# First attention of a fused block: side work laid anew around sixteen heads, queries and keys made one batch nearer to use, scores kept negative

### What is the reference?

```python
qkv = x @ W_w.T + W_b                       # x is layernorm(L0_attn_x), (16, 256, 128)
q, k, v = (z.reshape(b, s, H, hd).transpose(0, 2, 1, 3) for z in jnp.split(qkv, 3, axis=-1))
attn = jnp.einsum('bhqd,bhkd->bhqk', q, k) / jnp.sqrt(jnp.float32(d))
attn = jnp.where(causal[None, None], -jnp.inf, attn) + rpb[rel_idx].transpose(2, 0, 1)[None]
o = jnp.einsum('bhqk,bhkd->bhqd', jax.nn.softmax(attn, axis=-1), v)
y = x + o.transpose(0, 2, 1, 3).reshape(b, s, d) @ proj_w.T + proj_b
return layernorm(y) * ln_g + ln_b
```

### What does the change do?

In the loop over groups the pieces of side work of PE, ACT and DVE get other places (g, x). Queries and keys are projected two batches ahead instead of three, and their third part is made in group 2 instead of group 0 of the same batch. Queries are scaled by -SCALE0, the bias is negated by four new DVE instructions before the first row maximum, the maximum becomes a minimum, and the exponentials take scale=-1.0. POOL's small multiply that made `neg_top` goes away, and ACT waits for DVE directly. POOL masks all four parts of the bias ahead of its first subtraction. Left out below are the removed `neg_top` and `minus_one` tiles and the names of semaphores.

```diff
...
@@ -733,7 +732,7 @@
...
         def _(pe):
-            pe.wait_ge(s["flags"], 7)
+            pe.wait_ge(s["flags"], 6)
             turn_x(pe, 0)
@@ -759,18 +758,18 @@
...
                         weigh(pe, n - 1)
+                    if (g, x) == (0, 2) and 0 < b < B - 2:
+                        project(pe, b + 2)
+                    if (g, x) == (1, 2) and b:
+                        turn_o(pe, b - 1)
+                    if (g, x) == (2, 2) and b:
+                        turn_on(pe, b - 1)
+                    if (g, x) == (3, 1) and b:
+                        project_o(pe, b - 1)
+                    if (g, x) == (3, 2) and b + 1 < B:
+                        values(pe, b + 1)
                 for part in GATED.get(n, ()):
                     gate(pe, part)
-                if g == 1 and b + 1 < B:
-                    values(pe, b + 1)
-                if g == 2 and b + 3 < B:
-                    project(pe, b + 3)
-                if g == 2 and b:
-                    turn_on(pe, b - 1)
-                if g == 3 and b:
-                    project_o(pe, b - 1)
-                if g == 1 and b:
-                    turn_o(pe, b - 1)
             weigh(pe, last - 1)
@@ -848,9 +847,9 @@
...
             x, r = EXP_FIRST, m % args
-            act.wait_ge(s["neg_ok"], m + 1)
+            act.wait_ge(s["max_ok"], 2 * QUAD * (m + 1))
             for t, arg in ((1, high[r]), (0, low[r])):
-                act.activation(arg[:, x, :], arg[:, x, :], ACT.Exp, bias=neg_top[r][:, t:t + 1]
+                act.activation(arg[:, x, :], arg[:, x, :], ACT.Exp, bias=top[r][:, t, x:x + 1], scale=-1.0
                                ).then_inc(s["exp_ok"], 1)
@@ -860,7 +859,7 @@
...
             else:
-                act.activation(prob[m % 2][x], p_t[n % 2][:, 0:S + P], ACT.Exp).then_inc(s["prob_ok"], 1)
+                act.activation(prob[m % 2][x], p_t[n % 2][:, 0:S + P], ACT.Exp, scale=-1.0).then_inc(s["prob_ok"], 1)
 
@@ -905,16 +904,16 @@
...
                         send_fill(act, fill_of(n - 1))
-                    if x == 0 and g == 2 and b + 1 < B:
+                    if (g, x) == (0, 2) and b:
+                        copy_o(act, b - 1)
+                    if (g, x) == (1, 0) and 0 < b < B - 2:
+                        first_part(act, b + 2)
+                    if (g, x) == (2, 1) and b + 2 < B:
+                        second_part(act, b + 2)
+                    if (g, x) == (2, 3) and b:
+                        copy_ot(act, b - 1)
+                    if (g, x) == (3, 3) and b + 1 < B:
                         read_v(act, b + 1)
-                    if x == 0 and g == 1 and b:
-                        copy_o(act, b - 1)
-                    if x == 0 and g == 3 and b:
-                        copy_ot(act, b - 1)
-                    if x == 1 and g == 3 and b + 3 < B:
-                        first_part(act, b + 3)
-                    if x == 1 and g == 0 and b + 2 < B:
-                        second_part(act, b + 2)
             copy_o(act, B - 1)
@@ -943,17 +942,22 @@
...
 
+        def negate_bias(dve, q):
+            dve.wait_ge(s["biased"], q + 1)
+            of = bias_q[:, QUAD * q:QUAD * (q + 1), :]
+            dve.tensor_scalar(of, of, -1.0, None, ALU.mult).then_inc(s["bias_ok"], 1)
+
         def row_max(dve, m, x):
...
             if x == 0 and m < quads:
-                dve.wait_ge(s["biased"], m + 1)
+                dve.wait_ge(s["bias_ok"], m + 1)
             dve.wait_ge(s["scored"], n + 1)
...
                 dve.tensor_tensor_reduce(out=out[:, x, :], in0=p_s[n % banks][:, cols], in1=bias_q[:, h, at],
-                                         scale=1.0, scalar=-3.0e38, op0=ALU.add, op1=ALU.max,
+                                         scale=1.0, scalar=3.0e38, op0=ALU.add, op1=ALU.min,
                                          accum_out=top[r][:, t, x:x + 1]).then_inc(s["max_ok"], 1)
@@ -1008,8 +1012,8 @@
...
             dve.wait_ge(s["w_in"], 16 * 3)
-            dve.tensor_scalar(R.w_qkv[:, 0:P], R.w_qkv[:, 0:P], SCALE0, None, ALU.mult).then_inc(s["w_ok"], 1)
-            dve.tensor_scalar(R.b_qk[:, 0:1], R.b_qk[:, 0:1], SCALE0, None, ALU.mult).then_inc(s["w_ok"], 1)
+            dve.tensor_scalar(R.w_qkv[:, 0:P], R.w_qkv[:, 0:P], -SCALE0, None, ALU.mult).then_inc(s["w_ok"], 1)
+            dve.tensor_scalar(R.b_qk[:, 0:1], R.b_qk[:, 0:1], -SCALE0, None, ALU.mult).then_inc(s["w_ok"], 1)
 
@@ -1132,14 +1136,17 @@
...
 
-        def finish(dve, b):
-            residual(dve, b)
-            measure(dve, b)
+        def settle(dve, b):
             aggregate(dve, b)
...
                 affine(dve, b, k)
+
+        def finish(dve, b):
+            residual(dve, b)
+            measure(dve, b)
+            settle(dve, b)
 
@@ -1180,6 +1187,8 @@
...
             add_bv(dve)
+            for q in range(quads):
+                negate_bias(dve, q)
             for m in range(2):
@@ -1192,23 +1201,24 @@
...
                         if (g, x) == (0, 0):
-                            residual(dve, b - 2)
-                        if (g, x) == (0, 1):
-                            measure(dve, b - 2)
-                        if (g, x) == (0, 2):
                             aggregate(dve, b - 2)
+                        if (g, x) in ((0, 1), (0, 2)):
+                            centre(dve, b - 2, x - 1)
+                        if (g, x) == (0, 3):
+                            affine(dve, b - 2, 0)
                         if (g, x) == (1, 0):
-                            centre(dve, b - 2, 0)
-                            centre(dve, b - 2, 1)
-                        if (g, x) in ((1, 1), (1, 2)):
-                            affine(dve, b - 2, x - 1)
+                            affine(dve, b - 2, 1)
+                    if (g, x) in ((1, 2), (1, 3)) and 0 < b < B - 2:
+                        rest(dve, b + 2, (x - 2,))
                     if (g, x) == (2, 0) and b:
                         normalise(dve, b - 1)
-                    if (g, x) in ((3, 2), (3, 3)) and b + 3 < B:
-                        rest(dve, b + 3, (x - 2,))
-                    if (g, x) == (0, 3) and b + 2 < B:
+                    if (g, x) == (2, 3) and b + 2 < B:
                         third_part(dve, b + 2)
-            finish(dve, B - 2)
+                    if (g, x) == (3, 2) and b:
+                        residual(dve, b - 1)
+                    if (g, x) == (3, 3) and b:
+                        measure(dve, b - 1)
+            settle(dve, B - 2)
             e_bias(dve, 0)
@@ -1230,10 +1240,6 @@
...
                                    ALU.subtract).then_inc(s["low_ok"], 1)
-            pool.wait_ge(s["max_ok"], 2 * QUAD * (m + 1))
-            wait_if(pool, s["exp_ok"], 2 * (m - args + 1))
-            pool.tensor_tensor(neg_top[r][:], top[r][:, :, EXP_FIRST], R.minus_one[:].to_broadcast([P, 2]), ALU.mult
-                               ).then_inc(s["neg_ok"], 1)
 
@@ -1300,8 +1306,7 @@
...
             pool.memset(R.eps[:], LN_EPS).then_inc(s["flags"], 1)
-            pool.memset(R.minus_one[:], -1.0).then_inc(s["flags"], 1)
-            pool.wait_ge(s["flags"], 6)
+            pool.wait_ge(s["flags"], 5)
             pool.affine_select(out=R.ident[:], in_=R.ident[:], compare_op=ALU.not_equal, fill=1.0, base=0,
@@ -1325,15 +1330,13 @@
...
                       allow_small_or_imprecise_dtypes=True).then_inc(s["tables"], 1)
-            mask_bias(pool, 0)
-            mask_bias(pool, 1)
+            for q in range(quads):
+                mask_bias(pool, q)
             pool.iota(ids_of(R, range(NT)), [[1, NT], [0, 1]], base=0, channel_multiplier=NT)
...
             subtract_max(pool, 0)
-            mask_bias(pool, 2)
             subtract_max(pool, 1)
-            mask_bias(pool, 3)
             for n in range(last):
...
```

More of the change, by code:

```diff
@@ L393, in first_half @@
         bv_wide = sb("bv_wide", [P, P])
-        neg_top = [sb(f"neg_top{r}", [P, 2]) for r in range(args)]
         best, first, pos_f = sb("best", [P, NT]), sb("first", [P, NT]), x_stats[:, :, 0]
@@ L448, in first_half @@
             "route", "mask_ok", "ranked", "counted", "routed", "owned", "fill_zero",
-            "e_turned", "e_ids_ok", "e_x_ok", "e_up_ok", "e_pre_ok", "e_hid_ok", "e_down_ok", "e_y_ok", "fill_ok", "neg_ok", "biased",
+            "e_turned", "e_ids_ok", "e_x_ok", "e_up_ok", "e_pre_ok", "e_hid_ok", "e_down_ok", "e_y_ok", "fill_ok", "biased", "bias_ok",
             "zeros_ok", "ones_ok", "qk_mm", "part1", "part2", "part3", "rest_ok", "v_mm", "v_ok", "scored", "max_ok",
@@ L1926, in __init__ @@
         self.neg_half, self.eps, self.zeros = sb("neg_half", [P, 1]), sb("eps", [P, 1]), sb("zeros", [P, E * NT])
-        self.minus_one = sb("minus_one", [P, 1])
         self.mean_var, self.var_eps, self.rstd = sb("mean_var", [P, NT, 2]), sb("var_eps", [P, NT]), sb("rstd", [P, NT])
```

### What does the profiler show before the change?

How to read it: one execution, slowest core, us unless ns; L and a number is a source line. 1 busy time by engine, 2 the same in 40 slices (tenths; PEclk the granted TensorE clock), 3 DMA queues, 4 the chain that set the end, 5 groups by cost and what they waited for, 6 DMA issues and landing times.

```text
span 716.8 us, 15463 instructions
## 1 busy us (share of the span) xinstructions
PE 611.3 (85%) x4794; PEld 515.3 (72%) x4794; DVE 447.7 (62%) x1820; ACT 372.9 (52%) x905; POOL 470.0 (66%) x591
## 2 busy tenths in 40 slices
PE   5897899999999999899998089998994999999720
PEld 3585677777767777589997078787993999999620
DVE  6527988888888887554543464647771333333796
ACT  6624677777777777644443373323554333333331
POOL 8525478989889899645555572575774566666444
PEclk9658999999999999999999557999998999999965
DMA  8551554465444547147875300431112577773434
GB/s 259 167 166 75 195 150 139 143 177 166 135 145 152 149 145 237 49 146 225 239 238 168 110 16 0 143 114 42 55 54 87 178 233 233 245 237 94 140 118 118
DMA packets 68736, 105.42 MB, mean 147 GB/s; under 512 B 9584, under 2 KB 45936, under 8 KB 68656
## 3 DMA queue, kind: packets, MB, share of 16 engines
q1 hardware_dynamic: 58016, 77.84, 36.1%
q0 software_dynamic: 7616, 17.32, 6.8%
q10 hardware_dynamic: 3024, 9.29, 3.3%
HBM read 69.43 MB, written 34.98 MB: 146 GB/s over the span
## 4 chain that ended last, share of the span: by engine, by line
PE 64%; DVE 11%; POOL 8%; ACT 7%; issue 7%; DMA 2%; ACTq 0%; DVEq 0%; POOLq 0%; SPq 0%
PE a_p_s L1543 7%; POOL slots L1446 6%; PE a_p_o L646 4%; PE a_p_s L708 4%; PE a_p_s L618 4%; PE a_p_t L631 4%; PE a_p_t L633 3%; PE a_p_t L632 3%; PE a_p_t L723 3%; PE a_p_o L723 3%; PE a_p_misc L1555 3%; PE a_p_o L650 2%; PE a_p_t L1543 2%; PE a_p_qk L1555 2%; PE a_p_s L1507 2%
## 5 line engine op out<-in xcount | busy, mean ns | idle before, releaser
L1453 POOL DMA_INDIRECT tok<-a_e_ws,a_stacks x70 | 67.0, 957 | 43.2 <-DVE a_e_ws L1764 32.3
L863 ACT ACTIVATE a_prob_more<-a_p_t 128x384 f32<-128x384 f32 x128 | 63.1, 493 | 61.3 <-PE a_p_t L633 60.9
L955 DVE CUSTOM_DVE_ANT_0 a_high<-a_p_s,f_shared 128x256 f32<-128x256 f32 x168 | 69.8, 415 | 30.4 <-PE a_p_s L619 30.0
L1446 POOL DMA_INDIRECT slots<-k_xn,k_pos x64 | 64.6, 1010 | 28.4 <-issue 15.7
L1757 DVE TENSOR_TENSOR a_e_ws<-a_p_s,a_e_ws 128x512 f32<-128x512 f32 x39 | 27.0, 691 | 81.0 <-ACT a_e_ws L1670 81.0
L1230 POOL TENSOR_TENSOR a_high<-a_high,a_top 128x768 f32<-128x768 f32 x42 | 61.6, 1467 | 22.8 <-DVE a_top L955 22.2
L618 PE MATMUL a_p_s<-a_stacks 72*128 72x256 bf16 x256 | 73.4, 288 | 2.6 <-DVE a_top L955 2.0
L1276 POOL DMA_INDIRECT tok<-a_fill,a_e_ids x46 | 44.3, 963 | 43.4 <-DVE a_fill L1161 34.3
L1543 PE MATMUL a_p_s<-a_fill,a_stacks 128*128 128x256 f32 x236 | 58.5, 385 | 0.0
L619 PE MATMUL a_p_s<-a_stacks 72*128 72x128 bf16 x256 | 57.9, 226 | 0.0
L631 PE MATMUL a_p_t<-k_ident,a_low 128*128 128x128 f32 x168 | 49.0, 292 | 5.1 <-ACT a_prob_more L861 4.1
(11 more groups left out here) (294 smaller groups left out, 1894.7 us busy)
## 6 DMA issues: line engine op xcount, KB each, us to landing
a_stacks<-parts SPq DMA_DIRECT2D x64, 288.0 KB
a_stacks<-in_W SPq DMA_DIRECT2D x39, 384.0 KB, 3.3
a_e_ws<-in_W SPq DMA_DIRECT2D x23, 514.0 KB, 3.4
slots<-a_fill ACTq DMA_DIRECT2D x21, 432.0 KB, 5.8
parts<-a_part SPq DMA_DIRECT2D x32, 192.0 KB, 2.4
a_stacks<-slots SPq DMA_DIRECT2D x35, 144.0 KB, 3.2
a_fill<-slots SPq DMA_DIRECT2D x27, 144.0 KB, 2.6
k_x<-in_x SPq DMA_DIRECT2D x8, 256.0 KB, 4.4
```

The costliest lines, as they stand in the source:

```text
L863: act.activation(prob[m % 2][x], p_t[n % 2][:, 0:S + P], ACT.Exp).then_inc(s["prob_ok"], 1)
L955: dve.tensor_tensor_reduce(out=out[:, x, :], in0=p_s[n % banks][:, cols], in1=bias_q[:, h, at], scale=1.0, scalar=-3.0e38, op0=ALU.add, op ...
L1446: pool.indirect_dma_start(D["slots1"], bass.IndirectOffsetOnAxis(ap=R.pos[n][:, t:t + 1], axis=0), R.xn[:, t, :], None).then_inc(done, 16)
L1453: pool.indirect_dma_start(D["tok1"], bass.IndirectOffsetOnAxis(ap=x_in[r][:, k, P:P + 1].bitcast(I32), axis=0), y_out[r][:, k, :], None).t ...
```

### How fast was the old version?

| | before |
|---|---|
| time, median of 3 runs | 719.29 us (716.81 to 720.12) |
| profiled execution, own time / span | 719.62 us / 716.8 us |
| PE / DVE / ACT / POOL busy, share of the span | 85% / 62% / 52% / 66% |
| 92 to 292 us, summed from five stretches: PE / DVE / ACT / POOL busy in 200 us | 187.8 / 168.9 / 152.3 / 176.2 us |
| 100 to 290 us, POOL waiting at L1289 for DVE's `mean_var` | 7.5 us in 9 waits |
| mean granted TensorE clock of the span | 0.918 |

### What was predicted before the run?

PE's order sets the pace, with DVE and POOL work as per-batch floors. From 719.3 us, minus 15 us over some 14 batches, plus 3.5 us for the bias negations, gives 708 us; range 701 to 717 us.

### Faster or slower?

The edit cost 0.55% of the run time.

The changed kernel takes 720.69 us (median of 34 runs) against 718.23 us for the kernel before in the same comparison; the ratio is 1.0055, with a 95% interval of 1.0034 to 1.0076. It is slower by half a per cent, where 708 us was forecast. The profiled execution took 721.51 us, its span is 719.8 us.

What follows compares the result with a forecast made beforehand.

Steps and rivals of the forecast that it cites:

- the copy of o: ACT's copy just ahead of group 1's weighing, on PE's chain of waits once a batch; moving it to group 0 removes that wait.
- the 2.40 us of the detour: PE's chain leaves at 196.29 through ACT's exponential, a numerator and the copy of o, returning behind 198.69; 2.40 of 15.47 us.
- new small waits: Waits expected at other places in the batch, because side work gets no cheaper; about 1.1 of the 2.4 us given back.
- The sum of floors: Work per batch that limits the gain: DVE 13.2 us; POOL 14.0 us, or 13.3 us without its negations.
- A batch of 14.4 us: Forecast length of a first-attention batch, against 15.47 us before; over some 14 batches it saves 15 us.
- POOL's wait of 1.49 us ahead of a LayerNorm step: POOL's wait ahead of its subtractions, said to go because the aggregation moves two heads forward; 1.49 us.
- four small negations a batch: POOL's negations of the maximum, which the exponential no longer waits for; four of 0.18 us a batch go.
- The negations of the bias: Four negations of 1,024 columns ahead of the first row maximum; cost taken as 3.5 us, nearly all exposed.
- The bound of 5.5 us: Upper limit for the four bias negations at the start, from 0.69 us for 512 columns.
- The shorter lead of the stacks: Third part ready about 11 instead of 19 us ahead; late loads cost about 2 us a batch, ending near 730 us.

### Why was the prediction wrong?

The main cause of the measured outcome: the new places of the side work gain nothing as long as ACT runs its two exponentials in one burst with the numerators behind head 2 of each group. PE, which can be only two transposes ahead, then stands still behind that burst. An ordinary batch went from 15.47 to 15.61 us. With the exponentials one head earlier and all else as in the changed kernel, PE's transposes wait 0.7 us for ACT in 190 us instead of 7.0, a batch that no late load disturbs takes 14.84 us with PE busy for 39.99 of 40 us, and the kernel takes 0.9930 of the time before (0.9899 to 0.9961). With the same early exponentials and the side work at its old places, a batch takes 15.69 us. So in a batch with projections of queries and keys both moves are needed, and the change makes only one of them. In the last batches, which have none, the early exponentials gain with the old places too (14.05 against 15.15 us in batch 14).

- That PE goes through the copy of o once a batch, and that the change takes the copy off that path: right. PE's wait for the copy, 4.2 us in 190 us, is gone. Group 1 is 0.78 us shorter, but 0.45 us of PE's work has also left it.
- That the 2.40 us of the detour could be had, and 1.1 us of them be given back "as new small waits": this is the step that failed. All that the shorter way won was given back, and 0.14 us more. Group 3 became 0.89 us longer: the 0.45 us for the values moved into it, and the output projection, which now stands next to the weighing, costs 0.2 us of a batch (15.41 us with it one head later). The copy of o right behind the exponentials costs 0.14 us (15.47 us with it one head later). How the rest divides among the moved pieces stays open.
- The size of the detour was misread too. The 2.40 us are the length of a path through ACT, and not time in which PE is idle: PE was busy 37.56 of 40 us, so its idle time was 2.44/40 of 15.47 us, 0.94 us a batch. The sum of floors named DVE (13.2 us) and POOL (13.3 us), and left out PE, whose busy time alone is 14.5 us a batch by the same row, and whose unbroken work was later seen to take 14.84 us. A batch of 14.4 us, as forecast, is less than that; the most that any kernel tried here reached, in an undisturbed batch, was 0.63 us.
- That POOL's wait of 1.49 us ahead of a LayerNorm step and its four small negations a batch go: right, and worth nothing. With the negative scores alone, POOL's busy time in 40 us fell from 36.26 to 33.80 us and a batch took 15.48 us. In the changed kernel none of POOL's waits between 100 and 290 us is at the LayerNorm step, where it had waited 7.5 us before, but its waits for the row maxima grew from 7.8 to 24.8 us, and a batch takes 15.61 us.
- The negations of the bias: 3.5 us were forecast, 1.8 us measured. Four of them take 2.49 us together, and 0.59 us of idling ahead of the first row maximum are gone. The bound of 5.5 us came from a two-tensor instruction. The Trainium skill, "VectorE: DVE Perf Modes", section "The perf-mode tier table (the rule you actually need)", has the one-tensor float32 `tensor_scalar` in SBUF at twice the rate of `tensor_tensor`; the trace agrees, with 0.68 us for 1,024 columns in each record of a negation against 0.69 us for 512 columns of the two-tensor instruction, one operand of which lies in PSUM, where the table has the same rate for it.
- The shorter lead of the stacks, named as the way to the other side: its mechanism is real and was small here. In the changed kernel it shows as 1.4 us of waits in two places, and batch 9 is 0.65 us longer than before. It grows when batches get shorter: with early exponentials six of thirteen batches took 15.4 to 15.9 instead of 14.84 us, 4.4 us above 14.84 in all.

Of the 2.9 us between the profiled spans, 1.1 us lie ahead of batch 2, where the 1.8 us of the negations stand against shifts in a stretch of changing clock. Batches 2 to 12 without batch 9 make about 1.0 us, batch 9 0.65 us, and batches 13 and 14 0.9 us. Before, these last two had no projection of queries and keys and took 15.15 us; after, batch 13 has one and batch 14 none, and both stay at 15.61 us; so PE's own work doesn't set their length. How far the stretch ahead of 90 us adds to the difference in the medians stays open.

### What carries over to other kernels?

The length of a detour on the chain of waits is not what its removal gives: take the idle time of the engine that sets the pace in the same stretch, here 0.94 us and not 2.40 us a batch, as the first estimate of what there is to gain, and work out the floor of every engine, that one first. When two engines hand work to each other through two buffers, look for the longest burst that one of them runs between two hand-overs; side work may be moved about for nothing until that burst is broken, and breaking it may pay only together with the move, as it did here in the batches with projections. Count also what a move takes out of one stretch and puts into another before a stretch is called shorter. A shorter lead of a load that is free at today's pace can cost at tomorrow's.

### What did the runs show of the hardware?

The first 60 us of the attention run at a clock that changes between its two levels, 1.2 and 2.4 GHz. Up to 100 us the granted clock was at the half for 34.1 us in the trace of before, 41.0 us in the changed kernel, and 47.8 us with the places alone and also with the copy of o later; batch 2 began at 85.22, 86.30, 88.44 and 90.19 us in this order. In the two with 47.8 us the spans came out at 721.8 us each, although an ordinary batch of the last is as short as before. Each of these is one execution, and executions of one kernel differ as much: with the places alone, the four longest of twelve took 721.8 to 723.6 us at a mean granted clock of 0.907 to 0.913, the six shortest 717.0 to 718.9 us at 0.919 to 0.923, and the trace is of one of the longest (723.6 us). The Trainium skill, "TensorE: Matmul & The Clock Gate", section "What's actually happening", says that the number of matmuls done at the low clock differs from run to run of one kernel; the granted clocks of these executions agree. No two traces here are of the same kernel, so how much of these shifts belongs to the edits isn't shown. What follows is that edits worth 0.2 us a batch are better compared by the length of a batch at the full clock than by the total time.
